# First attention: the causal mask of the first 128 queries added by VectorE, its maxima taken one unit later

**Profiler page.** How to read it: one execution, slowest core, us unless ns; L and a number is a source line. 1 busy time by engine, 2 the same in 40 slices (tenths; PEclk the granted TensorE clock), 3 DMA queues, 4 the chain that set the end, 5 groups by cost and what they waited for, 6 DMA issues and landing times. The chain is left out here.

```text
span 1636.1 us, 37157 instructions
## 1 busy us (share of the span) xinstructions
PE 1445.5 (88%) x11608; PEld 1224.4 (75%) x11608; DVE 1144.7 (70%) x3225; ACT 806.1 (49%) x1695; POOL 753.9 (46%) x880
## 2 busy tenths in 40 slices
PE   4659999999999977999993558897999999987999
PEld 4635555555555547999992547896999999987998
DVE  7776766667667635777775954556888888865777
ACT  4316665666566655666664724553444444432222
POOL 1036666666666633555552167761444444441110
PEclk9999999999999998999996558998999999998999
DMA  5167777776766707888883423326676666733231
GB/s 158 65 176 197 183 183 190 203 176 178 196 171 179 178 22 234 250 254 247 249 242 124 165 102 103 99 82 190 215 221 213 217 214 213 223 98 101 83 87 58
DMA packets 193686, 275.71 MB, mean 169 GB/s; under 512 B 22672, under 2 KB 154256, under 8 KB 193584
## 3 DMA queue, kind: packets, MB, share of 16 engines
q1 hardware_dynamic: 173488, 229.72, 50.1%
q0 software_dynamic: 20096, 44.73, 8.1%
HBM read 193.29 MB, written 71.63 MB: 162 GB/s over the span
## 5 line engine op out<-in xcount | busy, mean ns | idle before, releaser
L802 POOL DMA_INDIRECT rows_out<-experts_y,experts_target x282 | 289.1, 1025 | 342.2 <-DVE experts_y L756 191.4
L1222 DVE TENSOR_REDUCE att_maxima<-att_bank_s 128x2 f32<-128x512 f32 (+1 forms) x384 | 257.3, 686 | 128.9 <-PE att_bank_s L961 128.7
L829 POOL DMA_INDIRECT rows_in<-xn,routing_slot x256 | 247.6, 967 | 118.5 <-issue 61.6
L623 PE MATMUL experts_y_ps<-experts_pack,experts_hT 128*128 128x128 f32 x2256 | 274.6, 275 | 0.0
L623 PEld LDWEIGHTS experts_y_ps<-experts_pack,experts_hT 128*128 128x128 f32 x2256 | 264.3, 192 | 0.0
L612 PE MATMUL experts_hid_ps<-experts_x_high,experts_w_high 128*128 128x256 f32 x844 | 251.4, 298 | 0.0
L612 PE MATMUL experts_hid_ps<-experts_x_high,experts_w_low 128*128 128x256 f32 x844 | 239.4, 284 | 0.0
L612 PE MATMUL experts_hid_ps<-experts_x_low,experts_w_high 128*128 128x256 f32 x844 | 239.3, 283 | 0.0
L1164 ACT ACTIVATE att_probs_a<-att_bank_t 128x512 f32<-128x512 f32 x256 | 152.5, 599 | 165.3 <-PE att_bank_t L990 165.3
L990 PE MATMUL att_bank_t<-member,att_k_dense 98*128 98x512 f32 x384 | 184.7, 483 | 2.1 <-ACT att_probs_a L1164 1.1
L957 PE MATMUL att_bank_s<-member,att_q_dense 96*128 96x512 f32 x384 | 171.2, 449 | 12.9 <-DMA member<-stacks 7.5
(11 more groups left out here) (194 smaller groups left out, 2903.6 us busy)
## 6 DMA issues: line engine op xcount, KB each, us to landing
experts_pack<-in_packs SPq DMA_DIRECT2D x70, 768.0 KB, 4.5
experts_pack<-in_packs SPq DMA_DIRECT2D x71, 578.0 KB
member<-stacks SPq DMA_DIRECT2D x256, 96.0 KB
experts_tok<-rows_in SPq DMA_DIRECT2D x141, 132.0 KB, 2.5
stacks<-att_parts SPq DMA_DIRECT2D x64, 256.0 KB
att_q_dense<-stacks SPq DMA_DIRECT2D x32, 384.0 KB
att_k_dense<-stacks SPq DMA_DIRECT2D x32, 384.0 KB
xnT<-route_xnT_now SPq DMA_DIRECT2D x16, 512.0 KB, 2.6
```

Of the source, the lines that this page charges most:

```text
L623: last = nc.tensor.matmul(y_ps[j % 2][:, s, :], hT[j % 2][:, c, s * P:(s + 1) * P], wp(j)[:, o + c * D:o + (c + 1) * D], start=(c == 0), s ...
L802: nc.gpsimd.indirect_dma_start(rows_out, at, y[j % NY][:, s, :], None).then_inc(y_out[j % NY], 16)
L829: nc.gpsimd.indirect_dma_start(rows, at, xn[:, t, :], None).then_inc(scattered, 16)
L1222: nc.vector.reduce_max(maxima[s % 2][:, t, members[0]:members[-1] + 1, g], bank_s[u % 3][:].rearrange("p (m k) -> p m k", m=len(members)), ...
```

**Starting point.**

| | before |
|---|---|
| median of 3 runs | 1642.31 us |
| profiled execution | 1637.75 us, its span 1636.1 us |
| PE busy | 1445.5 us (88%) |
| DVE busy | 1144.7 us (70%) |
| ACT busy | 806.1 us (49%) |
| POOL busy | 753.9 us (46%) |
| 300 to 400 us of the span, inside the first attention | PE 97.44, DVE 67.63, ACT 59.82, POOL 62.57 us busy of 100 |

**Computes.**

```python
def _L0_attn_ref(encodings, attn_W, attn_b, out_W, out_b):
    ...
    q, k, v = jnp.split(qkv, 3, axis=-1)
    scores = jnp.einsum('bhki,bhqi->bhkq', k, q) / math.sqrt(HS)
    mask = jnp.arange(n)[:, None] <= jnp.arange(n)[None, :]
    scores = jnp.where(mask, scores, jnp.float32(NEG_INF))
    prob = jax.nn.softmax(scores, axis=2)
    combined = jnp.einsum('bhkq,bhkl->bhql', prob, v)
    out = combined.transpose(0, 2, 1, 3).reshape(b, n, d)
    return out @ out_W + out_b
```

**Patch.** For the first 128 queries (units 0, 3, 6, 9) TensorE computes the scores alone and the product with the mask is gone. VectorE adds the mask, kept in SBUF as f32, to the bank and writes the sum into one of two new SBUF tiles; the addition signals `max_ready` in place of the reduction. A second instruction, `keep_first`, takes the maxima from that tile after unit 3g+1 has been reduced. `split_maxima` also waits for all four of them.

```diff
@@ -875,6 +875,7 @@
 
         v_ones = [sb(f"v_ones{i}", [P, 2, H, 32]) for i in range(2)]
         maxima = [sb(f"maxima{i}", [P, 2, HM, HG]) for i in range(2)]
+        masked = [sb(f"masked{i}", [P, HM * P]) for i in range(2)]
         minus_max = sb("minus_max", [P, 2, 2, HM, HG], BF16)
         max_rows = sb("max_rows", [2 * H, SEQ])
         probs_a = [sb(f"probs_a{i}", [P, HM, SEQ]) for i in range(2)]
@@ -897,6 +898,7 @@
         qk_filled, high_set, halves, stored_parts, v_filled, v_ready = (
             sem(n) for n in ("qk_filled", "high_set", "halves", "stored_parts", "v_filled", "v_ready"))
         score_in, shift_in = ([sem(f"{n}{i}") for i in range(2)] for n in ("score_in", "shift_in"))
+        first_kept = sem("first_kept")
         s_ready, max_ready, minus_ready, max_turned, max_kept, max_in = (
             sem(n) for n in ("s_ready", "max_ready", "minus_ready", "max_turned", "max_kept", "max_in"))
         t_ready, exp_done, probs_ready, weighed, oT_ready = (
@@ -954,9 +956,12 @@
                         pe.wait_ge(score_in[s % 2], STACKED * (s // 2 + 1))
                     wait(pe, max_ready, UNITS * s + (u - 2))
                     bank = bank_s[u % 3]
-                    nc.tensor.matmul(bank[:].rearrange("p (m k) -> p m k", m=len(members)), q_dense[s % 2][0:S_ROWS, g, t * P:(t + 1) * P],
-                                     k_member[s % 2][0:S_ROWS, members[0]:members[-1] + 1, g, 0:(t + 1) * P],
-                                     start=True, stop=False, skip_group_check=True)
+                    last = nc.tensor.matmul(bank[:].rearrange("p (m k) -> p m k", m=len(members)), q_dense[s % 2][0:S_ROWS, g, t * P:(t + 1) * P],
+                                            k_member[s % 2][0:S_ROWS, members[0]:members[-1] + 1, g, 0:(t + 1) * P],
+                                            start=True, stop=(t == 0), skip_group_check=True)
+                    if t == 0:
+                        last.then_inc(s_ready, 1)
+                        return
                     bank = bank[:].rearrange("p (m k) -> p m k", m=len(members))
                     nc.tensor.matmul(bank[:, :, t * P:(t + 1) * P], ident_bf,
                                      const_bf[:, C_MB:C_MB + P].unsqueeze(1).to_broadcast([P, len(members), P]),
@@ -1219,12 +1224,27 @@
                 if live(s):
                     g, t, members = unit(u)
                     dve.wait_ge(s_ready, UNITS * s + u + 1)
+                    if t == 0:
+                        n = HG * s + g
+                        wait(dve, first_kept, n - 1)
+                        nc.vector.tensor_tensor(masked[g % 2][:].rearrange("p (m k) -> p m k", m=HM),
+                                                bank_s[u % 3][:].rearrange("p (m k) -> p m k", m=HM),
+                                                const[:, C_MB:C_MB + P].unsqueeze(1).to_broadcast([P, HM, P]),
+                                                ALU.add).then_inc(max_ready, 1)
+                        return
                     nc.vector.reduce_max(maxima[s % 2][:, t, members[0]:members[-1] + 1, g],
                                          bank_s[u % 3][:].rearrange("p (m k) -> p m k", m=len(members)), AX.X).then_inc(max_ready, 1)
 
+            def keep_first(s, g):
+
+                if live(s):
+                    dve.wait_ge(max_ready, UNITS * s + 3 * g + 1)
+                    nc.vector.reduce_max(maxima[s % 2][:, 0, :, g], masked[g % 2][:].rearrange("p (m k) -> p m k", m=HM), AX.X).then_inc(first_kept, 1)
+
             def split_maxima(s):
 
                 dve.wait_ge(max_ready, UNITS * (s + 1))
+                dve.wait_ge(first_kept, HG * (s + 1))
                 wait(dve, max_turned, s)
                 high_max, low_max = (minus_max[:, :, a, :, :] for a in range(2))
                 nc.vector.tensor_scalar(high_max, maxima[s % 2][:], -1.0, None, ALU.mult).then_inc(minus_ready, 1)
@@ -1251,19 +1271,23 @@
                 reduce(b, 0)
                 if live(e): normalise(e, 0)
                 reduce(b, 1)
+                keep_first(b, 0)
                 reduce(b, 2)
                 if live(e): normalise(e, 1)
                 reduce(b, 3)
                 reduce(b, 4)
+                keep_first(b, 1)
                 reduce(b, 5)
                 reduce(b, 6)
                 if live(e): take_out(e)
                 reduce(b, 7)
+                keep_first(b, 2)
                 reduce(b, 8)
                 if live(a): subtract_high(a, 0)
                 reduce(b, 9)
                 if live(a): subtract_high(a, 1)
                 reduce(b, 10)
+                keep_first(b, 3)
                 reduce(b, 11)
                 if live(b): split_maxima(b)
 

```

**Forecast.** TensorE and VectorE were taken as nearly level before the turn back; a step of 15.54 - 0.50 + 0.60 - 0.1 = 15.54 us meant no steady change, perhaps a microsecond or two from the first steps: 1641 us, 8 in 10 between 1632 and 1649.

**Outcome.** The edit saved 0.87% of the run time.

The changed kernel takes 1626.65 us (median of 3 runs, 1626.56 to 1629.51) against 1642.31 us; the ratio is 0.9913, with a 95% interval of 0.99 to 0.9927. My range began at 1632 us, and the likeliest case was no change.

A forecast was written before the change was run, and what follows sets the result against it.

The forecast's parts named there:

- the likeliest case: Whole kernel: time within 0.2% of the kernel before, chance 0.38, against 0.33 faster and 0.29 slower.
- two chains are nearly level: Turn back at 326.24: TensorE hardly idles but needs VectorE's normalised output, ending at 326.02; about 0.1 us of slack.
- What a product is worth: TensorE: each wide mask product removed is worth about 0.25 us, four per sequence, 1.0 us a step if TensorE alone set the pace.
- Only two of the four products count: Before VectorE's gapless stretch: only two removed products shorten the way to it, 2 x 0.25 = 0.50 us.
- The fourth late reduction: VectorE after unit 10: falls in a stretch without a gap, adding about 0.60 us; the other three fall in idle time.
- 15.54 - 0.50 + 0.60 - 0.1 = 15.54: Steady step: old step less two products, plus one late reduction, less the slack, in us; no change.
- the slack: Turn back at 326.24: VectorE's normalised output is ready about 0.1 us before TensorE needs it.
- The case for faster that I named: Slack some 0.3 us, product gain 0.3 us: a step loses 0.3 us, kernel about 1632 us; chance of faster 0.33.
- The first steps: Start of the kernel, with nothing to normalise yet: perhaps a microsecond or two gained.

**Why the prediction was wrong.**

The main cause of the measured outcome, 1626.65 us in place of 1642.31 us: of the 0.92 us that the four mask products cost TensorE in a step (the work of one sequence on each engine), 0.54 us was won (15.54 to 15.00 us), because the fourth late reduction on VectorE (the maxima of the last group of heads, taken from the masked copy one unit later), whose 0.60 us would have eaten all but 0.05 us of the gain, also pushed the splitting of the maxima (two short instructions of VectorE) past two of GpSimd's selects (which set masked weights to zero). Beside the selects the splitting took 0.82 us, behind them it takes 0.33 us: 0.49 us less on the same path. I had put in the reduction and not the second effect. The products had a small part in it: with the late reductions and additions alone the splitting took 0.44 us, with the products gone alone 0.81 us, with both 0.33 us.

- **What sets the step.** I had said that two chains are nearly level before the turn back of the outputs, where TensorE transposes the second half of the weighed values into a bank that VectorE must have read: TensorE's own order of work, and VectorE's unbroken stretch from the projections' subtraction over the last reductions and the splitting to the normalised output. Right. The changed kernel waits there for VectorE, 0.33 us in a steady step, where the kernel before did not wait.
- **What a product is worth.** Forecast 0.25 us, measured 0.23 us: with the four products gone, nothing added on VectorE and GpSimd's two selects cut to one key, so that TensorE never waits for VectorE there, the step is 14.62 us and the kernel 1612.97 us; (15.54 - 14.62) / 4 = 0.23 us.
- **Only two of the four products count.** Forecast: 0.50 us on the way to VectorE's stretch. From a turn back to the first subtraction the kernel before needs 321.33 - 310.70 = 10.63 us, the changed one 317.55 - 307.40 = 10.15 us: 0.48 us. Right.
- **The fourth late reduction is on the path, the other three are not.** Forecast 0.60 us, and its place on the timeline is as forecast. Right, as far as the instruction itself goes: its successor starts 0.59 us after it.
- **The step that failed: "15.54 - 0.50 + 0.60 - 0.1 = 15.54".** This sum of the old step, two products, one late reduction and the slack took every other instruction of VectorE's stretch at its old length, and so put the change of the splitting at nothing. The two that split the maxima took 0.82 us together in the kernel before only because each ended with a select of GpSimd (0.02 and 0.04 us after it); alone they take 0.33 us. With 0.49 us off, and the slack of 0.17 us that was really there (0.22 us from VectorE's end to the turn back before, 0.05 us now) in place of 0.1, the sum is 15.54 - 0.48 + 0.60 - 0.49 - 0.17 = 15.00 us, the measured step. From the first such turn back to the last, the kernel before takes 608.06 - 139.84 = 468.2 us and the changed one 595.77 - 142.02 = 453.8 us: 14.5 us less. Ahead of these turns the changed kernel loses 2.2 us and behind them 1.2 us, which leaves the 11.1 us between the two traces. The remaining 4.6 us of the 15.7 us between the medians are what the traced execution of the kernel before was faster than its median; no slower one was traced, so where they lie is open. With one more select ahead of each of the two, on scratch tiles, the changed kernel took 1651.22 us and its splitting 1.17 us; with the two selects cut to one key it took 1625.18 us, no clear change. The kernel before with the same cut has a splitting of short instructions (0.18 and 0.19 us) and still took 1640.36 us, since TensorE set its pace.
- **The case for faster that I named** had the slack at 0.3 us and a product at 0.3 us, with 1632 us. The slack was 0.17 us and the product 0.23 us; that was not the way.
- **The first steps.** I expected them to gain a microsecond or two. In the two traces they lost 2.2 us: the first steady turn back comes at 142.02 us of the span in place of 139.84 us. That was a miss, too, if a small one; the last section shows what the traces say of it. It was not tried by itself.

The row that warned of it stood in the trace of the kernel before: the first instruction of the splitting in its first two sequences took 0.18 us and the second 0.19 us (the minima of their groups are 181 and 192 ns), while the medians are 304 and 559 ns. For the first sequence (113.98 us) GpSimd has not begun its selects; for the second the splitting begins 0.03 us after a select has ended:

```profile
124.14 0.64 POOL L1290 TENSOR_SCALAR_AFFINE_SELECT att_probs_b<-att_probs_b 128x512 f32<-128x512 f32 x1
...
124.81 0.18 DVE L1230 TENSOR_SCALAR att_minus_max<-att_maxima 128x32 bf16<-128x32 f32 x1
```

One shape, one kernel and two lengths suggest that something outside the instruction is in its time.

On this the Trainium skill, "SBUF — State Buffer", section "Who interferes with whom", says that VectorE and GpSimd share a pair of SBUF ports which one instruction holds as a whole, that a VectorE instruction with two inputs in SBUF contends with a GpSimd instruction that reads SBUF, that tensor_scalar can do so in its two-port mode, and that tensor_reduce never does. The traces agree: the splitting's two instructions, a tensor_scalar and one with two SBUF inputs, grew from 0.18 to 0.67 us and from 0.19 to 0.56 us beside a select, while the reductions, from a bank or from SBUF, stayed at 0.68 us (the one from SBUF at 319.54 us of the changed kernel, most of it beside a select, took 0.67 us). That the tensor_scalar was in its two-port mode is not shown by itself.

**What to carry to other kernels.**

When a row's minimum and median are far apart for one shape, or a small instruction ends just when another engine's does, price it as a wait that moves with its position and not as a length. Then ask of every instruction that a change shifts whom it will then run beside; a delay of 0.60 us here was nearly free, since the instruction behind it had been waiting for 0.49 us anyway. And keeping GpSimd's work away from such short instructions of VectorE can be worth as much as shortening VectorE: with the products gone and nothing added, cutting the two selects to one key, which changes the output, took the kernel from 1621.6 to 1612.97 us, some 7.8 us after the kernel before on each chip is allowed for. Where TensorE sets the pace it is worth nothing: in the kernel before the same cut left the time at 1640.36 us against 1640.82 us.

**What the runs showed of the hardware that was not expected.**

- VectorE's wait for GpSimd is inside its busy time: a split instruction of 0.18 us shows as 0.30, 0.65 or 0.67 us busy, with no idle time and no releaser before it. Neither the busy share nor the list of waits points to it. It ended 0.02 to 0.05 us after the select in each case that is shown, and where both instructions of the splitting were long (the kernel before, and the changed kernel with two more selects) one of them got through per select. GpSimd's indirect DMA issues did this little or not at all: in the kernel after one begins at 321.04 us, while the second split instruction (321.06) takes 0.19 us. But with the products gone and the selects cut, the second split instruction took 0.26 us at 313.88 us, as an issue began at 313.92 us, and 0.19 us at 445.45 us, as one began at 445.50 us; what makes the difference is open.
- The first steps. In the first sequences VectorE comes late out of the routing work, and in the changed kernel it works without a wait from before 100 us to 111 us; there the late reductions had no idle time to fall into. TensorE did less in 100 to 110 us (4.68 us busy in place of 5.49 us), and the granted clock was lower for a while after it: 0.76 and then 0.90 in the two stretches of 10 us behind, where the trace of the kernel before has 1.00. The stretches of 10 us (span; busy us and count of PE, PEld, DVE, ACT, POOL; granted clock, DMA share, GB/s), before and then after:

```profile
100.00:110.00 10.00, 5.49 (x17) 2.92 (x16) 9.29 (x22) 0.00 (x0) 0.00 (x0) 1.00 0.80 182
110.00:120.00 10.00, 7.94 (x37) 4.41 (x36) 8.41 (x17) 2.52 (x6) 0.00 (x0) 1.00 0.51 156
```

```profile
100.00:110.00 10.00, 4.68 (x11) 2.73 (x12) 9.62 (x24) 0.00 (x0) 0.00 (x0) 1.00 0.78 178
110.00:120.00 10.00, 8.11 (x27) 4.66 (x26) 8.99 (x18) 1.59 (x4) 0.00 (x0) 0.76 0.33 103
```

A mean of 0.76 means that part of the second stretch ran at 1.2 in place of 2.4 GHz. The dip is not bound to these stretches: the changed kernel with the selects cut, whose VectorE and TensorE have the same instructions here, has 1.00 in 110 to 120 us and 0.83 in 120 to 130 us. Nor is it clear that the kernel before never has one. Its executions on the first chip took 1637.72 to 1643.21 us at mean granted clocks of 0.946 to 0.949, and the traced one is at 0.949, among the fast. So what of the 2.2 us is due to the clock, what to VectorE's queue and what to the execution that happened to be traced stays open.
